# Feed-forward layer and top-k attention: one low half moved to GpSimd, two small operations moved to ScalarE, layer-two products reordered

## The edit

VectorE's `last_hid_to_lo` goes: GpSimd subtracts all 8 chunks. VectorE's `copy_rest` and its negated maximum (a step of `topk_round`) go: ScalarE does both, the copy ahead of `pt_to_hi`, the negated maximum at the head of `exps`. In layer two, `ffn_out` is split in two: the 16 matmuls on `hid_hi` of tiles 0 and 1 come first, then `attend(a, 1)`, then the 8 matmuls on `hid_lo` of each of the two tiles. The number of matmuls is unchanged. In the first turn the copy and two other functions of ScalarE change places.

```diff
@@ TensorE
-            def ffn_out(a, g, j):
-                if a is None and j == TILES - 1:
-                    dst = tr_ps[0][:, 0:D]
-                else:
-                    dst = y_ps[1 - j // 2][:, (j % 2) * D:(j % 2 + 1) * D]
+            def out_bank(a, j):
+                return tr_ps[0][:, 0:D] if a is None and j == TILES - 1 else y_ps[1 - j // 2][:, (j % 2) * D:(j % 2 + 1) * D]
+
+            def ffn_out_hi(a, g, j):
+
+                dst = out_bank(a, j)
...
-                    mm(dst, hid_hi[:, c, rows], w2_hi[:, c, :], start=c == 0, stop=False)
-                    mm(dst, hid_hi[:, c, rows], w2_lo[:, c, :], start=False, stop=False)
+                    mm(dst, hid_hi[:, c, rows], w2_hi[:, c, :], start=c == 0 and j != 1, stop=False, skip_group_check=True)
+                    mm(dst, hid_hi[:, c, rows], w2_lo[:, c, :], start=False, stop=False, skip_group_check=True)
+
+            def ffn_out_lo(a, g, j):
+                dst = out_bank(a, j)
+                rows = slice(j * P, (j + 1) * P)
+                if j == 0:
+                    pe.wait_ge(hid_lo_made, KF * (g + 1))
                 for c in range(KF):
-                    if j == 0 and c == 0:
-                        pe.wait_ge(hid_lo_made, (KF - 1) * (g + 1))
-                    if j == 0 and c == KF - 1:
-                        pe.wait_ge(last_lo_made, g + 1)
-                    last = mm(dst, hid_lo[:, c, rows], w2_hi[:, c, :], start=False, stop=c == KF - 1)
+                    last = mm(dst, hid_lo[:, c, rows], w2_hi[:, c, :], start=False, stop=c == KF - 1, skip_group_check=True)
                 last.then_inc(ffn_made, 1)
...
                 ffn_in(g, 7, banks)
-                ffn_out(a, g, 0)
+                ffn_out_hi(a, g, 0)
+                ffn_out_hi(a, g, 1)
                 if a is not None:
                     attend(a, 1)
-                ffn_out(a, g, 1)
+                ffn_out_lo(a, g, 0)
+                ffn_out_lo(a, g, 1)
                 if n is not None:
                     scores(n, 0)
                 if a is not None:
                     transpose_x2n(a, 0)
-                ffn_out(a, g, 2)
+                ffn_out_hi(a, g, 2)
+                ffn_out_lo(a, g, 2)
                 if a is not None:
                     transpose_x2n(a, 1)
-                ffn_out(a, g, 3)
+                ffn_out_hi(a, g, 3)
+                ffn_out_lo(a, g, 3)
@@ ScalarE
             def exps(a, p):
+                act.wait_ge(topk_step, (2 * a + p) * STEPS + 2)
+                func(neg_max[:, 2 * p:2 * p + 2], top[:, 2 * p:2 * p + 2, 0], ACT.Identity, scale=-SCALE).then_inc(neg_max_made, 1)
+                act.wait_ge(neg_max_made, 2 * a + p + 1)
                 for t in range(2):
                     j = 2 * p + t
-                    act.wait_ge(topk_step, (2 * a + p) * STEPS + 3)
                     func(probs[:, j, :], score[:, j, :], ACT.Exp, bias=neg_max[:, j:j + 1], scale=SCALE).then_inc(probs_made, 1)
+
+            def copy_rest(a, p):
+                act.wait_ge(picked_made, TILES * a + 2 * p + 2)
+                if isinstance(a, int) and a == 0 and p == 0:
+                    act.wait_ge(pool_zeroed, 4)
+                rest = picked[:, 2 * p:2 * p + 2, P:2 * P].rearrange("p j (r c) -> p j r c", c=32)
+                func(rest[:, :, 1:3, 0:SR], rest[:, :, 0:1, 0:SR].to_broadcast([P, 2, 2, SR]), ACT.Copy).then_inc(rest_copied, 1)
...
@@ ScalarE, first turn
+                first_values_to_hi()
+                copy_rest(0, 0)
                 pt_to_hi(0, 0)
-                first_values_to_hi()
                 copy_k(1, 1)
                 exps(0, 1)
                 xt_to_hi(1)
                 other_keys_to_hi(0)
+                other_keys_to_hi(1)
+                copy_rest(0, 1)
                 pt_to_hi(0, 1)
-                other_keys_to_hi(1)
@@ ScalarE, turn
                 relu(g, 1, banks)
                 relu(g, 2, banks)
                 if a is not None:
+                    copy_rest(a, 0)
                     pt_to_hi(a, 0)
                     exps(a, 1)
                 for c in range(3, 6):
...
                 relu(g, 6, banks)
                 if a is not None:
+                    copy_rest(a, 1)
                     pt_to_hi(a, 1)
                 relu(g, 7, banks)
@@ VectorE
-                if r == 0:
-                    dve.wait_ge(topk_step, done + 2)
-                    nc.vector.tensor_scalar(neg_max[:, 2 * p:2 * p + 2], top[:, 2 * p:2 * p + 2, 0], -SCALE, None,
-                                            ALU.mult).then_inc(topk_step, 1)
...
-            def copy_rest(a, p):
-
-                dve.wait_ge(picked_made, TILES * a + 2 * p + 2)
...
-                nc.vector.tensor_copy(rest[:, :, 1:3, 0:SR], rest[:, :, 0:1, 0:SR].to_broadcast([P, 2, 2, SR])).then_inc(rest_copied, 1)
-
...
-            def last_hid_to_lo(g):
...
-                nc.vector.tensor_tensor(hid_lo[:, KF - 1, :], hid[:, (KF - 1) % HID_RING, :], hid_hi[:, KF - 1, :],
-                                        ALU.subtract).then_inc(last_lo_made, 1)
@@ GpSimd
-                for c in range(KF - 1):
+                for c in range(KF):
                     hid_to_lo(g, c)
```

More of the change, by code:

```diff
@@ L30 @@
 ROUNDS = TOPK // 8
-STEPS = 4 * ROUNDS + 1
+STEPS = 4 * ROUNDS
 SCALE = float(D) ** -0.5
@@ L176, in gated_block @@
         scores_made, scaled_part, scaled_made = sem("scores_made"), sem("scaled_part"), sem("scaled_made")
-        topk_step, probs_made = sem("topk_step"), sem("probs_made")
+        topk_step, neg_max_made, probs_made = sem("topk_step"), sem("neg_max_made"), sem("probs_made")
         picked_made, rest_copied, inv_made = sem("picked_made"), sem("rest_copied"), sem("inv_made")
@@ L183, in gated_block @@
         z_made, hid_made, hid_hi_made = sem("z_made"), sem("hid_made"), sem("hid_hi_made")
-        hid_lo_made, last_lo_made = sem("hid_lo_made"), sem("last_lo_made")
+        hid_lo_made = sem("hid_lo_made")
         x2b_made, ffn_made, y_made, y_stored = sem("x2b_made"), sem("ffn_made"), sem("y_made"), sem("y_stored")
@@ L640, in relu @@
                 act.wait_ge(z_made, KF * g + c + 1)
[L642 to L647, removed]
+                if above_zero(KF * g + c - HID_RING + 1):
+                    act.wait_ge(hid_lo_made, KF * g + c - HID_RING + 1)
                 func(hid_hi[:, c, :], banks[c % len(banks)][:], ACT.Relu, bias=b1[:, c:c + 1]).then_inc(hid_hi_made, 1)
@@ L786, in topk_round @@
                 done = (2 * a + p) * STEPS
-                at = 0 if r == 0 else 4 * r + 1
+                at = 4 * r
                 for t in range(2):
@@ L814, in pick @@
                                                    accum_out=denom[:, j:j + 1]).then_inc(picked_made, 1)
-            def copy_rest(a, p):
-                dve.wait_ge(picked_made, TILES * a + 2 * p + 2)
-                if isinstance(a, int) and a == 0 and p == 0:
-                    dve.wait_ge(pool_zeroed, 4)
-                rest = picked[:, 2 * p:2 * p + 2, P:2 * P].rearrange("p j (r c) -> p j r c", c=32)
-                nc.vector.tensor_copy(rest[:, :, 1:3, 0:SR], rest[:, :, 0:1, 0:SR].to_broadcast([P, 2, 2, SR])).then_inc(rest_copied, 1)
             def invert(a, p):
@@ L883, in first_turn @@
                 pick(0, 0)
-                copy_rest(0, 0)
                 invert(0, 0)
@@ L891, in first_turn @@
                 pick(0, 1)
-                copy_rest(0, 1)
                 invert(0, 1)
@@ L936, in turn @@
                     pick(a, 0)
-                    copy_rest(a, 0)
                     invert(a, 0)
@@ L945, in turn @@
                     pick(a, 1)
-                    copy_rest(a, 1)
                     invert(a, 1)
@@ L951, in turn @@
                     pt_to_lo(a, 1)
-                last_hid_to_lo(g)
                 if n is not None:
```

## The computation

```python
def read(query, mem_state):                      # top 32 of 154 scores per token
    q, k, v = query @ Wq.T + bq, mem_state @ Wk.T + bk, mem_state @ Wv.T + bv
    scores = einsum('btd,bsd->bts', q, k) / 16
    vals, idx = top_k(scores, 32)
    scores = full(-inf).at[idx].set(vals)
    return einsum('bts,bsd->btd', softmax(scores), v) @ Wo.T + bo

x = x + tanh(g_xattn) * read(layernorm(x), ctx)
h = relu(layernorm(x) @ W1 + b1)                 # 256 -> 1024
x = x + tanh(g_ffn) * (h @ W2 + b2)              # 1024 -> 256
```

## The kernel as it stood

| what | value |
|---|---|
| time, median of 3 (lowest to highest) | 285.53 us (284.4 to 287.28) |
| profiled execution, its own time | 285.29 us |
| its span in the profile | 283.3 us |
| mean granted TensorE clock | 0.988 |
| busy PE / DVE / ACT / POOL | 258.6 / 218.5 / 132.5 / 178.5 us |
| chain that ended last | PE 38%, DVE 35%, issue 15%, ACT 5% |

### One profiled run, no edit

The page is one execution under the profiler, slowest core; times in us unless marked ns, Lnnn a source line. Parts: engine busy times, 40 slices in busy tenths (PEclk is TensorE's granted clock), DMA queues, the critical chain, the costliest instruction groups (busy, mean ns, idle before and its releaser), DMA issues.

```text
span 283.3 us, 5896 instructions
## 1 busy us (share of the span) xinstructions
PE 258.6 (91%) x1626; PEld 227.7 (80%) x1626; DVE 218.5 (77%) x805; ACT 132.5 (47%) x236; POOL 178.5 (63%) x205
## 2 busy tenths in 40 slices
PE   7878897879989899889988999989988999999996
PEld 6754475669968898779977997889877997998895
DVE  2699989996997879976997699887997699641021
ACT  3564556570296027731576029702673038604810
POOL 2565689599667836696377816784559736753910
PEclk9797999999999999999999999999999999999999
DMA  6961201203020203020210202020000000010001
GB/s 232 407 237 68 76 0 33 89 0 111 21 94 0 78 37 111 0 74 37 68 43 0 109 2 111 0 74 37 37 0 0 37 37 2 0 39 37 1 3 74
DMA packets 7007, 17.11 MB, mean 60 GB/s; under 512 B 816, under 2 KB 2384, under 8 KB 6736
## 3 DMA queue, kind: packets, MB, share of 16 engines
q1 hardware_dynamic: 6720, 16.77, 16.1%
q10 hardware_dynamic: 272, 0.16, 0.2%
HBM read 12.44 MB, written 4.19 MB: 59 GB/s over the span
## 4 chain that ended last, share of the span: by engine, by line
PE 38%; DVE 35%; issue 15%; ACT 5%; DVEq 2%; DMA 2%; POOL 1%; SPq 0%; ACTq 0%; POOLq 0%
DVE top L795 7%; DVE left L804 7%; PE y_ps L446 6%; DVE hid_lo L868 5%; PE y_ps L439 5%; PE y_ps L440 5%; DVE picked L813 4%; PE z_ps L417 3%; PE z_ps L415 3%; PE z_ps L416 3%; DMA xt_in<-x_t 2%; PE sc_ps L360 2%; PE tr_ps L403 2%; PE y_ps L392 2%; DVE score L775 2%
## 5 line engine op out<-in xcount | busy, mean ns | idle before, releaser
L1090 POOL TENSOR_TENSOR hid_lo<-hid,hid_hi 128x512 fp32r<-128x512 f32 x56 | 73.7, 1323 | 30.3 <-ACT hid L649 18.6
L439 PE MATMUL y_ps<-w_hi,hid_hi 128*128 128x256 f32 x248 | 61.8, 287 | 0.0
L648 ACT ACTIVATE hid_hi<-z_ps,small_in 128x512 fp32r<-128x512 f32 x60 | 41.5, 691 | 42.0 <-PE z_ps L417 39.3
L440 PE MATMUL y_ps<-w_lo,hid_hi 128*128 128x256 f32 x248 | 60.7, 283 | 0.0
L415 PE MATMUL z_ps<-x2nt_hi,w_hi 128*128 128x512 f32 x120 | 48.8, 406 | 0.0
L440 PEld LDWEIGHTS y_ps<-w_lo,hid_hi 128*128 128x128 f32 x248 | 47.4, 191 | 0.3
L439 PEld LDWEIGHTS y_ps<-w_hi,hid_hi 128*128 128x128 f32 x248 | 47.3, 191 | 0.5
L417 PE MATMUL z_ps<-x2nt_hi,w_lo 128*128 128x512 f32 x120 | 47.5, 396 | 0.0
L416 PE MATMUL z_ps<-x2nt_lo,w_hi 128*128 128x512 f32 x120 | 47.5, 395 | 0.0
L636 ACT ACTIVATE x2nt_hi<-tr_ps 128x512 fp32r<-128x512 f32 x16 | 9.6, 600 | 74.9 <-PE tr_ps L403 74.9
L446 PE MATMUL y_ps<-w_hi,hid_lo 128*128 128x256 f32 x248 | 36.5, 286 | 7.6 <-DVE hid_lo L868 7.6
(11 more groups left out here) (137 smaller groups left out, 513.1 us busy)
## 6 DMA issues: line engine op xcount, KB each, us to landing
x_all<-x SPq DMA_DIRECT2D x8, 512.0 KB, 3.6
out<-y SPq DMA_DIRECT2D x15, 256.0 KB, 2.0
xt_in<-x_t SPq DMA_DIRECT2D x7, 512.0 KB, 3.3
w_in<-w SPq DMA_DIRECT2D x2, 1024.0 KB, 8.2
wvo_in<-w_vo SPq DMA_DIRECT2D x1, 513.0 KB, 6.9
xt_in<-x_t SPq DMA_DIRECT2D x2, 256.0 KB, 5.9
ctx_in<-ctx_t SPq DMA_DIRECT2D x1, 462.0 KB, 7.6
stacked<-values SPq DMA_DIRECT2D x9, 32.0 KB, 1.9
```

Of the source, the lines that this page charges most:

```text
L439: mm(dst, hid_hi[:, c, rows], w2_hi[:, c, :], start=c == 0, stop=False)
L440: mm(dst, hid_hi[:, c, rows], w2_lo[:, c, :], start=False, stop=False)
L648: func(hid_hi[:, c, :], banks[c % len(banks)][:], ACT.Relu, bias=b1[:, c:c + 1]).then_inc(hid_hi_made, 1)
L1090: nc.gpsimd.tensor_tensor(hid_lo[:, c, :], hid[:, c % HID_RING, :], hid_hi[:, c, :], ALU.subtract).then_inc(hid_lo_made, 1)
```

## Forecast, written ahead of the run

TensorE was taken to bound the loop's turns. Stall 3.6 - ended waits 1.9 + new wait 0.6 = 2.3 us, 16 over seven turns; last turn -1.5, first +1: 285.5 + 15.5 = 301 us, range 293 to 307.

## On the chip

The kernel now needs 3.4% more time.

The changed kernel takes 295.31 us, the median of 10 runs (294.54 to 296.29), against 286.18 us for the kernel before in the same comparison: a ratio of 1.0336, 95% interval 1.0301 to 1.0372. It is slower by about 3.4%.

The account below looks back on a forecast made before the run.

Parts of the forecast that it names:

- the price of a turn: Each of seven turns with attention and feed-forward work: 3.6 us stall - 1.9 waits + 0.6 new wait = 2.3 us slower.
- the two ends of the kernel: First and last turns: the first turn's new order costs about 1 us; the last, without attention, gets back about 1.5 us.
- other way out: Copies hidden because VectorE's lighter load shifts the turn; the 13.4 us of waits falls away alone, about 273 us; faster: 0.06.
- The stall: TensorE's transposes of each picked pair start 1.8 us later, awaiting ScalarE's copy behind both ReLUs; about 3.6 us a turn.
- The waits that end: TensorE's waits on VectorE for low halves of chunk 7 and the first attention pair: at most 1.9 us a turn saved.
- The new wait on x2: TensorE's transposes of normalised x2 wait 0.6 us a turn, as GpSimd's eighth subtraction delays that normalisation by 1.32 us.

## Review

### Why the prediction was right, and where its terms were off

The prediction was a slowdown from 285.5 to 301 us (293 to 307), from one cause: the copy of the picked rest stands in ScalarE's program behind both ReLUs of a chunk, and TensorE's transposes wait for it. Measured: 295.31 us against 286.18 us, slower by 3.4% (interval 3.0% to 3.7%). The mechanism held, and the price of a turn too; the two ends of the kernel did not. The prediction's other way out, that the copies are hidden and the old waits alone fall away, comes to 272 us by its own numbers and not to 273 us; with the copies out of the way the kernel did come near it, at 276.5 us.

**The main cause.** In the changed kernel TensorE idles for 3.2 us in each turn of 32.99 us for two copies of 0.29 us each. With the copies moved one chunk forward on the same engine, nothing else changed, the idle time fell to 0.3 us a turn and the kernel's time to 276.9 us. With them put back on VectorE the kernel took 276.5 us. So the place in ScalarE's order costs about 18 us, and ScalarE as such costs little: 0.4 us between the two runs. That 0.4 us is a balance: with the copies on ScalarE, one chunk forward, a middle turn was 0.37 us longer than with them on VectorE (30.17 and 29.80 us), and the stretch before the first layer-one matmul was 1.5 us shorter (38.73 and 40.26 us). The copy could have run 3.2 us earlier in one turn: the picks ended at 150.36 us, the copy began at 153.56 us.

The Trainium skill, in "Perfetto Trace Analysis" (section "Tensor Engine Instruction (MATMUL, LD_WEIGHTS)"), says that ScalarE, VectorE and GpSimd are strictly first in, first out. The trace agrees: the copy begins at 153.56, 0.57 us after the second ReLU (152.99) and right behind it, though its input had been there for 3.2 us.

**The stall.** Predicted was that the transposes start 1.8 us later for each pair, 3.6 us a turn. Counted in the same way, from start to start, they start 1.85 and 1.70 us later, 3.55 us a turn. The copy took the 0.3 us estimated. The idle time that the list of waits gives is smaller (1.69 and 1.54 us) because it is counted from the modelled end of the last matmul.

**The waits that end.** Predicted 1.9 us a turn, the whole of TensorE's two waits on VectorE. Both ended. But the run with only the copy moved (293.88 us) showed that this does not need the rest of the change: there they ended as well. With TensorE stalled for the copies, GpSimd's `xt_lo` was over or about to end when VectorE's subtraction for chunk 7 began, and in all turns but the first and the last that took 0.69 to 0.70 us, where 2.37 us was its median before (the section on the hardware has the lines). So in the changed kernel the move of the low half and the new order of layer two buy nothing in a turn: with the low half put back on VectorE the kernel was faster, at 291.48 us, and a turn of it took 32.1 us, as with only the copy moved, where layer two had its old order. The parts other than the copy pay only once the copies no longer stall: with the copies back on VectorE a turn is 29.80 us, 1.04 us under the 30.84 us before. Which of them pays there is not shown.

**The new wait on x2.** Predicted 0.6 us a turn for GpSimd's later normalisation. It was somewhat more: in one turn the transposes of x2 for the two pairs start, counted from the matmuls ahead of them, 0.20 and 0.62 us later than with the low half back on VectorE, and a turn of that kernel was 0.86 us shorter. The list of waits shows only 0.45 us of it.

**The turn.** 3.6 - 1.9 + 0.6 = 2.3 us predicted, 2.13 us measured in the five middle turns. With 3.55 and 0.82 us for the stall and the new wait, 2.2 us are left for the waits that ended. Each term was within 0.3 us; the errors of the two smaller ones, 0.3 us and 0.2 us, cancel in part.

**The step that failed: the two ends of the kernel.** The sum took 16 us for seven turns, all alike; measured were 0.90 + 10.67 + 2.71 = 14.3 us. It took 1 us more for the first turn's new order; the stretch before the first layer-one matmul became 4.10 us shorter. It took back 1.5 us in the last turn; nothing came back (25.6 us both times). These misses partly cancel; together they are why the time rose by 9.1 us and not by 15.5 us.

The last turn had no wait to lose: the six waits for chunk 7's low half lie in the first six of the eight turns with a feed-forward layer, and the last two had none. For the same reason the last turn with attention rose by more than the middle ones: it had only 0.51 us of the old waits to lose. The first turn with a feed-forward layer rose by less because it had more to lose: the two old waits were longest there (1.34 and 1.79 us), and TensorE also waited 1.46 us for the picked columns. The prediction had left this last wait out when it called the matmuls back to back except at two waits: the list before has 5.2 us for the picked columns, the rest of it ahead of that turn. In that turn of the changed kernel, behind a wait of 2.24 us for the copy, the granted clock also stood at the lower level (1.2 GHz) from 53.8 to 57.2 us, and its mean over the turn was 0.95 against 1.00 before.

The first end is the larger miss, 5.1 us. About 1.4 us of it lie ahead of all that the change touches: VectorE began to scale the first scores at 12.70 us before and at 11.31 us after, with a mean granted clock of 0.87 (part of the stretch at the lower level, 1.2 GHz) and 1.00 up to there; the profiled executions of all six kernels lie between 11.31 and 12.80 us at this point. The other 2.7 us come behind it. Three kernels with the copy and the negated maximum on ScalarE (the changed one, the one with earlier copies, the one with the low half back) took 26.8 us from there to the first layer-one matmul, against 29.55 before, 29.1 with the copy alone moved and 27.5 with the copy back on VectorE. So 2.1 us of it go with the negated maximum, a step of 0.19 us on VectorE; the next section shows why it is worth more than its length. Whether the remaining 0.6 us belong to the copy or to the clock, which was at the lower level for 3.4 us of that stretch with the copy back on VectorE, is not shown.

### What to carry to other kernels

An engine's program is a queue: when an operation on a chain of waits goes to an idler engine, look first at what stands ahead of it in that queue at the moment when its input is ready, and count those durations as its cost. An engine that is busy for half of the time can still be the late one if the work ahead is triggered by the very instruction that the consumer has just finished. And waits that a new stall has swallowed are no gain: a part of a change may pay only after another part is mended, so test parts singly and together. What a turn in the middle costs does not hold for the first and the last: read from the list of waits in which turns a wait occurs before multiplying it.

### What the runs showed of the hardware that was not expected

VectorE's subtraction for chunk 7 was not slow by its size but held by GpSimd. In the kernel before, VectorE's and GpSimd's timelines of one turn:

```profile
...
122.87 2.37 DVE L868 TENSOR_TENSOR hid_lo<-hid,hid_hi 128x512 fp32r<-128x512 f32 x1 [0.55 <-issue]
...
```

```profile
...
122.30 2.38 POOL L1047 TENSOR_TENSOR xt_lo<-xt_in,xt_hi 128x1024 fp32r<-128x1024 f32 x1
...
```

GpSimd's `xt_lo` ran from 122.30 to 124.68, and VectorE's subtraction, begun inside it, ended at 125.24, 0.56 us after it. Where the copies' stall had moved the two apart (the kernel with only the copy moved, 293.88 us), its durations, least, median and most in ns, were:

```profile
...
L871 DVE TENSOR_TENSOR hid_lo<-hid,hid_hi x8: 692/692/1134, 60.6 to 277.7; 128x512 fp32r<-128x512 f32 x8
...
```

In the kernel before they were:

```profile
...
L868 DVE TENSOR_TENSOR hid_lo<-hid,hid_hi x8: 693/2372/2698, 60.9 to 270.5; 128x512 fp32r<-128x512 f32 x8
...
```

The same instruction takes 0.69 us alone and 2.37 us or more when it begins inside `xt_lo`. The kernel before shows both: in its first six turns with a feed-forward layer the subtraction began inside `xt_lo` and took 2.37 to 2.70 us; in the last two, where no `xt_lo` ran beside it, it took 0.69 and 0.79 us. TensorE's six waits for chunk 7 lie in exactly those six turns. So the 1.2 us wait for chunk 7 that the change set out to remove was a meeting of two engines, not a lack of VectorE's time.

The copy of the picked rest was held in the same way while it stood on VectorE. In the kernel before its durations were:

```profile
...
L822 DVE COPY picked<-picked x16: 215/217/1248, 21.8 to 241.6; 128x104 f32<-128x104 f32 x16
...
```

In each of the seven turns with attention and feed-forward work, the copy of the first pair began inside one of GpSimd's subtractions of `hid_lo` and took 1.15 to 1.25 us; all others took 0.21 or 0.22 us.

The first stretch shows the same with the picks, and it tells why the negated maximum was worth more than its 0.19 us. In the kernel before, GpSimd and then VectorE:

```profile
...
17.96 1.27 POOL L1012 TENSOR_TENSOR values<-values,vo_bias 128x512 f32<-128x512 f32 x1 [1.38 <-ACT values L588]
...
19.19 2.41 POOL L1038 TENSOR_TENSOR w_lo<-w_in,w_hi 128x1024 fp32r<-128x1024 f32 x1
...
```

```profile
...
18.14 1.26 DVE L813 SCALAR_TENSOR_TENSOR picked<-left,probs 128x154 f32<-128x154 f32 x1
...
19.34 2.44 DVE L813 SCALAR_TENSOR_TENSOR picked<-left,probs 128x154 f32<-128x154 f32 x1
...
```

In the changed kernel:

```profile
...
16.61 1.36 POOL L1002 TENSOR_TENSOR values<-values,vo_bias 128x512 f32<-128x512 f32 x1 [1.61 <-ACT values L595]
...
```

```profile
...
16.53 0.31 DVE L825 SCALAR_TENSOR_TENSOR picked<-left,probs 128x154 f32<-128x154 f32 x1
...
16.76 1.38 DVE L825 SCALAR_TENSOR_TENSOR picked<-left,probs 128x154 f32<-128x154 f32 x1
...
```

Before, the first pick began 0.18 us behind GpSimd's addition and was held by it, and the second met the subtraction for layer one's weights. After, the first pick began 0.08 us ahead of the addition and ran free; the second was held by the addition alone and was done at 18.14 us, 0.22 us after the subtraction for the weights had begun. The time from the start of the first scaling of scores to the start of the second pair's was 9.32 and 9.01 us in the two kernels with the negated maximum on VectorE (the kernel before and the one with only the copy moved) and 6.96 to 6.97 us in the four with it on ScalarE. In each of those four the first pick began ahead of GpSimd's addition, in each of the two behind it. So a fraction of a microsecond decided the meeting, and the meeting is worth about 2 us. Each kernel was profiled in one execution.

The Trainium skill, in "SBUF — State Buffer" (section "Who interferes with whom"), says that a VectorE instruction with two inputs in SBUF contends with a GpSimd instruction that reads SBUF, that the shared port pair is an exclusive lock, and that the order of issue decides which of the two blocks. The lines of VectorE's subtraction agree: begun inside `xt_lo`, it takes 2.37 us and ends 0.56 us behind it; alone it takes 0.69 us.
